# Issuing half of the attention gathers between two scratch writes

## The edit

In step i SyncE used to begin with the gathers of half 1 for batch i+1. Now it issues the gathers of half 1 for batch i+2 near the end of step i, after the scratch write of Q for batch i+3 and ahead of that of K. These are the same gathers as before, one batch on, since the next step is i+1; they wait for slot 7 of the softmax scores of batch i, as before.

```diff
--- before.py
+++ after.py
@@ -189,9 +189,9 @@
 
             return not isinstance(b, int) or 2 <= b < B
 
-        def not_first(i):
-
-            return not isinstance(i, int) or i > -1
+        def not_second(i):
+
+            return not isinstance(i, int) or i > -2
 
         def norm_batch(n):
 
@@ -296,10 +296,6 @@
 
             def step(i, p):
                 q = 1 - p
-                if has(i + 1) and not_first(i):
-                    stacks_free(1, i + 1)
-                    gather(0, qs, q_out, 1, i + 1, q)
-                    gather(1, ks, k_out, 1, i + 1, q)
                 if has(i):
                     load_maxima(1, i, p)
                 if isinstance(i, int) and i == 0:
@@ -338,6 +334,11 @@
                             wait_dma(sp, qk_in[half], i + 1, q, GATHERS)
                             apart(sp)
                     spread(0, qn, q_split, q_out, i + 3, q)
+                if has(i + 2) and not_second(i):
+                    stacks_free(1, i + 2)
+                    gather(0, qs, q_out, 1, i + 2, p)
+                    gather(1, ks, k_out, 1, i + 2, p)
+                if has(i + 3):
                     spread(1, kn, k_split, k_out, i + 3, q)
                 if isinstance(i, int) and i == -1:
```

## What the kernel has to compute

```python
gamma, beta = t @ attn_gamma_w.T, t @ attn_beta_w.T
h = gamma[:, None] * rmsnorm(x) + beta[:, None]
q, k, v = split(h @ W_q.T), split(h @ W_k.T), split(h @ W_v.T)   # (16, 16 heads, 256, 16)
attn = softmax(scale * einsum('bnqd,bnkd->bnqk', q, k), axis=-1)
o = einsum('bnqk,bnkd->bnqd', attn, v)                            # heads joined again
x = x + (t @ attn_alpha_w.T)[:, None] * (o @ W_o.T)
h = ffn_gamma * rmsnorm(x) + ffn_beta                             # both from t
x = x + ffn_alpha * (silu(h @ gate_w.T) * (h @ hidden_w.T) @ out_w.T + out_b)
out = ((x - mean) * rsqrt(var + eps) * weight + bias + tanh(t @ lin_w.T + lin_b)) * weight + bias
```

## Where the time went without the edit

| | us |
|---|---|
| median of 3 runs | 631.78 (631.27 to 633.78) |
| the profiled execution's own time | 634.62 |
| its span | 632.8 |
| TensorE busy, matmuls | 598.9 (95%) |
| VectorE busy | 444.2 (70%) |
| ScalarE busy | 335.1 (53%) |
| GpSimd busy | 299.7 (47%) |
| DMA queue of the kernel, share of 16 engines | 41.3% |

### Profiler output for the unedited kernel

The page is one execution under the profiler, slowest core; times in us unless marked ns, Lnnn a source line. Parts: engine busy times, 40 slices in busy tenths (PEclk is TensorE's granted clock), DMA queues, the critical chain, the costliest instruction groups (busy, mean ns, idle before and its releaser), DMA issues.

```text
span 632.8 us, 14938 instructions
## 1 busy us (share of the span) xinstructions
PE 598.9 (95%) x5542; PEld 517.9 (82%) x5542; DVE 444.2 (70%) x808; ACT 335.1 (53%) x720; POOL 299.7 (47%) x371
## 2 busy tenths in 40 slices
PE   8888999999999999999989899999999999999994
PEld 7765677776777777777657799999999999999993
DVE  8665778777777888777762467667666677766764
ACT  2325676676666677767664244444444444444431
POOL 6222143343343344334210366667776666676644
PEclk9768999999999999999999899999999999999998
DMA  5957777778867677866401001111111110011110
GB/s 150 274 171 173 224 191 216 195 182 211 228 190 208 198 192 199 227 207 179 109 10 64 2 2 42 43 41 41 42 41 41 41 33 27 23 41 41 43 42 33
DMA packets 39660, 73.11 MB, mean 116 GB/s; under 512 B 4649, under 2 KB 17577, under 8 KB 39625
## 3 DMA queue, kind: packets, MB, share of 16 engines
q1 hardware_dynamic: 39624, 72.64, 41.3%
HBM read 42.60 MB, written 29.43 MB: 114 GB/s over the span
## 4 chain that ended last, share of the span: by engine, by line
PE 68%; DMA 11%; SPq 8%; DVE 5%; issue 4%; ACT 3%; POOL 1%; DVEq 0%; POOLq 0%; ACTq 0%
PE g L792 15%; PE mx L792 14%; PE st L792 14%; DMA qs<-nmt 9%; PE pv L792 7%; PE pv L1019 5%; PE st L1003 5%; SPq L280 4%; PE mx L963 3%; DVE kn L673 2%; DVE neg_max L654 2%; ACT kn L570 1%; SPq L294 1%; SPq L272 1%; PE g L906 1%
## 5 line engine op out<-in xcount | busy, mean ns | idle before, releaser
L654 DVE TENSOR_REDUCE neg_max<-mx 128x4 f32<-128x1024 f32 x128 | 156.6, 1223 | 58.2 <-PE mx L963 57.9
L510 ACT ACTIVATE prob<-st 128x1024 f32<-128x1024 f32 x128 | 131.3, 1025 | 93.8 <-PE st L1003 90.3
L444 POOL TENSOR_TENSOR qs<-prob,qs 128x256 fp32r<-128x256 f32 x128 | 101.6, 794 | 81.1 <-ACT qs L582 79.3
L792 PE MATMUL st<-xn,w_ffn 128*128 128x256 f32 x768 | 100.9, 281 | 0.0
L792 PE MATMUL mx<-xn,w_ffn 128*128 128x256 f32 x768 | 100.7, 281 | 0.0
L792 PEld LDWEIGHTS mx<-xn,w_ffn 128*128 128x128 f32 x768 | 94.6, 190 | 0.4 <-issue 0.4
L792 PEld LDWEIGHTS st<-xn,w_ffn 128*128 128x128 f32 x768 | 93.8, 188 | 0.0
L1003 PE MATMUL st<-qs,ks 64*128 64x256 f32 x512 | 65.1, 333 | 12.1 <-DMA qs<-nmt 9.5
L412 POOL TENSOR_TENSOR x_sb<-x_sb,tmp 128x512 f32 (+1 forms) x16 | 20.7, 1291 | 106.6 <-DVE tmp L691 106.6
L792 PE MATMUL pv<-w_ffn,qs 128*128 128x256 f32 x384 | 65.9, 280 | 4.0 <-POOL qs L444 3.9
L1003 PEld LDWEIGHTS st<-qs,ks 64*128 64x128 f32 x512 | 38.7, 187 | 37.8 <-DMA qs<-nmt 12.8
(11 more groups left out here) (90 smaller groups left out, 896.5 us busy)
## 6 DMA issues: line engine op xcount, KB each, us to landing
qs<-qk_scratch SPq DMA_DIRECT2D x64, 192.0 KB, 4.4
ks<-qk_scratch SPq DMA_DIRECT2D x64, 192.0 KB, 5.3
qk_scratch<-qn SPq DMA_DIRECT2D x16, 512.0 KB, 2.8
qk_scratch<-kn SPq DMA_DIRECT2D x16, 512.0 KB, 2.8
crow<-cond_rows SPq DMA_DIRECT2D x16, 384.0 KB, 3.8
x_sb<-in_x SPq DMA_DIRECT2D x16, 256.0 KB, 4.2
qk_scratch<-qn SPq DMA_DIRECT2D x16, 256.0 KB, 3.0
qk_scratch<-kn SPq DMA_DIRECT2D x16, 256.0 KB, 3.6
```

What stands on the lines that cost most here:

```text
L444: gp.tensor_tensor(h_lo[:, j, :], h_full[:, j, :], plain(h_hi[:, j, :]), ALU.subtract).then_inc(hl_done[j], 1)
L510: sc.activation(prob[:, k:k + 2, :, :].rearrange("p k t q -> p (k t q)"), st[:].rearrange("p e n -> p (e n)"), ACT.Exp, scale=SCALE).then_ ...
L654: ve.reduce_max(neg_max[:, u // HS, :, 0, u % HS, :], mx[:].rearrange("p e (t k) -> p e t k", t=TT), AX.X, negate=True).then_inc(max_done[ ...
L792: op = te.matmul(out, lhs(l, k), rhs(r, k), start=start and k == 0 and n == 0, stop=stop and k == tiles - 1 and n == 2)
```

## On the chip

The kernel now needs 1.1% less time.

The kernel with the change takes 627.86 us (626.3 to 629.3, 4 runs) against 632.78 us (631.27 to 634.04, 4 runs) for the kernel before beside it: a ratio of 0.9886, 95% interval 0.9846 to 0.9926. The prediction was 625.8 us, with a range of 621 to 633 us. Lines behind the change have a number higher by one, so L1004 and L669 here are L1003 and L668 of before; L270, L272, L280 and L294 are unchanged.

What follows compares the result with a forecast made beforehand. TensorE was taken as almost full, its one repeated idle wait (9.5 us) the most to gain. Maxima landing 0.4 to 0.7 us earlier over about 12 steps give 5 to 8 us, taken as 6: 631.8 - 6 = 625.8 us, range 621 to 633.

Steps and rivals of the forecast that it cites:

- the wait of slot 4 for this load: TensorE's one repeated idle wait, for the maxima of half 1: 9.5 us over 12 waits, 0.65 us in the step shown.
- the four gathers fit into the gap: SyncE has 1.87 us free between scratch writes of Q and K; four calls of about 1.95 us go there.
- push the write of K back by about 0.8 us: On SyncE, K's scratch write begins at about 200.5 instead of 199.72 in the step shown.
- leave SyncE free before VectorE has the maxima: SyncE is ready for the maxima at about 201.6; VectorE delivers them only at 202.79.
- let the load begin 0.4 us sooner: SyncE starts the load of the maxima at most 0.47 us sooner, about 0.4 us expected.
- the earlier issue of the load: SyncE issues the load of the maxima about 0.4 us sooner; with emptier DMA engines it lands 0.4 to 0.7 us earlier.
- the emptier DMA engines ahead of it: Transfers ahead of the load carry the same bytes but start earlier; with earlier issue, it lands 0.4 to 0.7 us earlier.
- the hole of 0.6 us in the work of the DMA engines: DMA engines were only 37% busy from 200 to 201 us; the moved gathers fill that hole of 0.6 us.
- The way to the other side: K's write ahead of the maxima drains 0.5 us a step slower, losing 6 us: 638 us; slower by over 0.5%: 0.10.
- about 12 steps of 0.5 us each: Maxima landing 0.4 to 0.7 us earlier over about 12 steps of the loop saves 5 to 8 us, taken as 6.

## Looking back

### Why the prediction was right

**The outcome.** The softmax scores of a batch are computed in eight slots, and slot 4, the first of the second half, needs a small load, the maxima of half 1 (two transfers of 8 KB). Forecast were 6 us less, from the wait of slot 4 for this load (9.5 us in 12 waits before). Measured were a ratio of 0.9886, which is 7 us of 632 (4.7 to 9.7 us by its interval), 4.9 us between the medians, and 5.3 us in the profiled pair. The main cause is that the four large gathers of half 1 (192 KB each), which stood right ahead of this load, now go about 3 us earlier in the step, so that the load lands in time and the wait is gone from the loop: in the 12 steps behind the start-up it came 10 times for 6.1 us before and never after, and these steps took 225.33 us before and 220.36 us after. TensorE is now busy without a gap in the loop, which is why the 11 steps after the first are all of 18.43 to 18.45 us, and why no more than this can be had from the wait.

**SyncE's time.** The prediction said that the four gathers fit into the gap between the two scratch writes, push the write of K back by about 0.8 us, leave SyncE free before VectorE has the maxima, and let the load begin 0.4 us sooner. The write of K moved by 0.68 us, and the load began 0.03 us after the maxima were ready instead of 0.47 us: 0.44 us sooner. The gathers took 2.36 us to issue in the gap, where the prediction took 1.95 us from the trace of before, and 0.1 us of waits stood ahead of them instead of 0.5 us; the two misses cancel.

**What shortened the path.** The prediction credited two things together, the earlier issue of the load and the emptier DMA engines ahead of it, and gave them 0.4 to 0.7 us. The sum came out well, but with the gathers in the gap the first of the two counts for nothing (what it would be worth with the gathers where they were is not shown), so its size is partly luck: it was held near the truth by the wait itself, beyond which nothing can be gained. With the gathers in the gap and the load held back by tiny stores until 1.51 us after the maxima were ready, 1.04 us later than in the kernel before, slot 4 still did not wait, and the steps took what they take with the change (220.35 against 220.36 us). The load landed in at most 3.45 us from its issue, against 5.20 us before. So the gain is the second term, and it is larger than the hole of 0.6 us in the work of the DMA engines that the prediction gave for it: at least 1.75 us in the steps compared, of which the kernel can use only the 0.65 us of the wait. The load stands behind the gathers of half 1, and it got free of them because they went 3.2 us earlier in the step: the first is issued 1.02 us after the write of Q begins, instead of 4.25 us. With two more transfers of 192 KB directly ahead of the load, in every step, the wait was back five times in ten steps (1.7 us in all, and the 12 steps took 221.34 us); with the same two behind it there was none (220.35 us).

The Trainium skill, "DMA: Bandwidth & Descriptors", section "Queues, rings and completion order", says that on each DMA engine the descriptors of a queue are consumed in ring order, though a later one may finish its write before an earlier one. By that a small transfer stands behind the large ones issued before it. The traces agree with the order: with the gathers ahead of them, the writes of K land 5.4 and 6.1 us after their issue instead of 2.8 and 3.5 us.

**The way to the other side.** The prediction named one: the write of K, later and overlapping the gathers, now lies directly ahead of the load, and might drain slower by 0.5 us a step beyond what is saved, for 638 us. Half of it happened. K's write does land 2.6 us later after its issue, and 0.68 us later issued; but the load of the maxima did not suffer. The margin of the write's own reader, the gathers of K of half 0, is small and was not in the prediction: in the step shown they are issued 0.5 us after the write landed by estimate, and twice between 100 and 290 us SyncE had to wait for the write, for 0.8 us in all, at no cost to TensorE.

**How often, and how much.** The prediction counted about 12 steps of 0.5 us each, and that was nearly so: one step after the start-up gave 1.22 us, the 11 after it 0.34 us each (3.75 us), the rest 0.7 us, together 5.7 us. The steps of before differ among themselves (18.43 to 19.08 us), so a term read off one step with a wait of 0.65 us is too large for the mean; the first step made up for it.

**Order alone is not the cause.** With the load of the maxima put ahead of the gathers and nothing moved into the gap, TensorE waited 33.9 us for K's gathers, and the kernel took 1.056 times the time of before. The gathers have to go early; it is not enough that the load goes first. Part of that time is a lower granted clock (0.933 to 0.956 in its four executions, 0.966 to 0.979 in seven of the kernel before).

**What stays open.** How the 1.75 us divide between the filled hole (DMA share of 0.37 before, 1.05 after, in the microsecond that begins 3 us after the write of Q) and the gathers' own way to landing, 4.4 to 5.4 us, which used to end just ahead of the load, was not measured by itself. That 384 KB more ahead of the load cost only about 0.1 us a step does not settle it, since how long before slot 4 the load lands without them was not measured; those bytes went to DRAM and not into the stacks, so they are no exact copy of the gathers either. With the gathers of Q alone in the gap, and those of K still right ahead of the load but issued 1.1 us earlier than before, the loop was as fast as with all four, so two of them are enough.

### What to carry to other kernels

When a small load is waited for, look at what its queue had been given just before, not only at when it is issued: here the issue could be 1 us later at no cost, while the same load right behind large gathers took at least 1.75 us longer to land. Put large transfers with a late date into a gap of the issuing engine that lies ahead of the urgent one, and check the first reader of whatever they push back. To judge such a change, compare the lengths of steady steps in the two traces; the whole times carry start-up differences as large as the effect.

### What the runs showed of the hardware that was not expected

- With the load of the maxima put ahead of the gathers, a wait of TensorE of about 2 us in a step was followed by a lower granted clock in some steps. Busy time around the wait of 2.15 us that ended at 188.84 (columns: engines, granted clock, DMA share, GB/s):

```profile
186.00:188.00 2.00, 0.69 (x7) 0.32 (x5) 1.29 (x4) 1.41 (x3) 0.00 (x0) 1.00 0.97 180
188.00:190.00 2.00, 1.16 (x9) 0.71 (x13) 0.32 (x1) 0.61 (x4) 0.00 (x0) 0.70 1.08 328
190.00:192.00 2.00, 2.00 (x19) 0.96 (x12) 1.62 (x4) 0.00 (x0) 0.00 (x0) 0.50 1.04 254
192.00:194.00 2.00, 2.00 (x20) 1.73 (x19) 1.00 (x3) 0.76 (x1) 1.04 (x2) 0.95 0.32 87
```

  The clock was at 0.50, the 1.2 GHz level, from 190 to 192 us, and back at 2.4 GHz by 194 us, and the step took 22.18 us. Other steps with a wait of this size (2.29 us up to 146.07, 1.77 us up to 210.62) kept the full clock and took 20.3 to 20.8 us. What tells the two kinds of steps apart was not found. The kernel with the change shows the same once, in its start-up: after a wait of 1.92 us that ended at 56.59 the clock was 0.50 from 58 to 61 us. After the waits of up to 0.8 us in the loop of the kernel before, no fall is seen (a mean of 1.00 from 83.58 to 290.12 us).
- The start-up is not the same from run to run. The write of Q whose start is 43.47 us in the trace before begins between 41.94 and 46.62 us in six traces of kernels whose SyncE program is the same up to there. In the run of the change it was the latest, 3.15 us after that of before; a step later both stood at 65.19 and 64.79 us, as the granted clock was 0.91 there, against 0.76 before, and the wait for the load in that stretch 1.92 us, against 2.55 us.
- The median of the kernel before was 632.78, 636.5 and 635.36 us in three sets of executions, a difference nearly as large as the gain, while the change and the five experiments that keep gathers in the gap all lay at 626.36 to 628.21 us. What moved it is not known.
